# Two passes over 403 edge groups instead of 404, in a two-layer graph network

### What is the reference?

```python
agg_sum = segment_sum(x[src], dst)                    # pass 1
out1 = batch_norm(x @ W_self1 + (agg_sum / deg) @ W_neigh1)
agg_max = segment_max(relu(x @ W_pool + b_pool)[src], dst)   # pass 1
out2 = batch_norm(x @ W_self2 + agg_max @ W_neigh2)
x = layernorm(x + leaky_relu(out1 + out2))            # between the passes
score = exp(clip(sum_head(K[src] * Q[dst] / sqrt(12) * (edge_attr @ We + be)), -5, 5))   # pass 2
h = segment_sum(V[src] * score, dst) / (segment_sum(score, dst) + 1e-6)
x = layernorm(x + h)
```

### What was edited?

The number of groups becomes 403. The last turn has three groups and is joined with the drain, and no engine works on group 403. As the last turn is not a full one, it finishes no strip: there are 97 strips and not 98, and 236 nodes and not 174 are left to the stage after pass 1.

```diff
+GROUPS = FULL + 1
+LASTG = GROUPS - (TURNS - 1) * R
-NS = TURNS - LATE
+NS = TURNS - 1 - LATE
 REST = N - NS * SW
...
-            for p in range(peel):
+            for p in range(min(peel, turns - 1)):
...
-            last = turns - unrolled
+            last = turns - (max(unrolled, 1) if per == R else unrolled)
             if peel < last:
                 with eng.Fori(peel, last) as i:
                     turn(i, range(per), lambda r: True)
-            for p in range(last, turns):
+            final = LASTG if per == R else per
+            for p in range(last, turns - 1):
                 turn(p, range(per), lambda r: True)
-            turn(turns, range(lag), lambda r: r < 0)
+            turn(turns - 1, range(final + lag), lambda r: 0 <= (turns - 1) * per + r and r < final)
...
-            return isinstance(t, int) and not LATE <= t < TURNS, t - LATE
+            return isinstance(t, int) and not LATE <= t < TURNS - 1, t - LATE
...
-            for g in range(FULL // R * R, NG):
+            for g in range(FULL // R * R, GROUPS):
...
-                for r in range(R):
+                for r in range(LASTG):
                     gather(TURNS - 1, r)
...
-            for at in range(late_step(TURNS, 2), 8 * (QUADS // 2) + 11):
+            for at in range(late_step(TURNS - 1, LASTG + 2), 8 * (QUADS // 2) + 11):
```

More of the change, by code:

```diff
@@ L506, in _ @@
             with irregular(pool):
-                pool.wait_ge(s_msg, NG + AHEAD)
+                pool.wait_ge(s_msg, GROUPS + AHEAD)
                 pool.memset(same_head, 1.0).then_inc(s_mask, 1)
@@ L631, in exp @@
                     ahead = ready(i, r + 2)
-                    act.wait_ge(s_qc, min(ahead, NG + AHEAD) if isinstance(ahead, int) else ahead)
+                    act.wait_ge(s_qc, min(ahead, GROUPS + AHEAD) if isinstance(ahead, int) else ahead)
                     scores = sc[:, r % 2, :].rearrange("p (j h) -> p j h", j=J)
@@ L836, in _ @@
             pipeline(dve, turn1, 4, peel=XTURNS + 1, between=(count_descents, count_outside, count_early))
-            dve.wait_ge(s_acc, NG + AHEAD)
-            dve.wait_ge(s_accm, NG + AHEAD)
-            dve.wait_ge(s_scan, NG + AHEAD)
+            dve.wait_ge(s_acc, GROUPS + AHEAD)
+            dve.wait_ge(s_accm, GROUPS + AHEAD)
+            dve.wait_ge(s_scan, GROUPS + AHEAD)
             with irregular(dve):
@@ L1275, in _ @@
             pipeline(pe, turn1, 3, peel=XTURNS)
-            pe.wait_ge(s_acc, NG + AHEAD)
-            pe.wait_ge(s_accm, NG + AHEAD)
+            pe.wait_ge(s_acc, GROUPS + AHEAD)
+            pe.wait_ge(s_accm, GROUPS + AHEAD)
             with irregular(pe):
@@ L1410, in _ @@
             pipeline(pe, turn2, 3, unrolled=TURNS - T0)
-            pe.wait_ge(s_ec, NG + AHEAD)
-            pe.wait_ge(s_tc, NG + AHEAD)
-            pe.wait_ge(s_acc2, NG + AHEAD)
+            pe.wait_ge(s_ec, GROUPS + AHEAD)
+            pe.wait_ge(s_tc, GROUPS + AHEAD)
+            pe.wait_ge(s_acc2, GROUPS + AHEAD)
             for h, (t0, t1) in enumerate(LAST):
```

### What did one profiled run look like?

The page is one execution under the profiler, slowest core; times in us unless marked ns, Lnnn a source line. Parts: engine busy times, 40 slices in busy tenths (PEclk is TensorE's granted clock), DMA queues, the critical chain, the costliest instruction groups (busy, mean ns, idle before and its releaser), DMA issues.

```text
span 4164.6 us, 105693 instructions
## 1 busy us (share of the span) xinstructions
PE 3761.3 (90%) x30382; PEld 3256.1 (78%) x30382; DVE 2326.0 (56%) x5943; ACT 1510.8 (36%) x4210; POOL 3074.4 (74%) x3246
## 2 busy tenths in 40 slices
PE   7988888888888888888799999999999999999998
PEld 6777777777777777777678888888888888888887
DVE  6555555555555555555645555555555555555576
ACT  4333333333333333333443333333333333333354
POOL 7777777777777777777457777777777777777775
PEclk9999999999999999999889999999999999999998
DMA  3111111111111111111134444444444444444443
GB/s 95 40 39 39 40 39 40 39 39 40 39 40 39 40 39 39 40 39 40 38 112 118 119 118 118 117 118 118 119 119 118 117 118 118 119 118 118 115 125 96
DMA packets 208849, 331.25 MB, mean 80 GB/s; under 512 B 73021, under 2 KB 156664, under 8 KB 208792
## 3 DMA queue, kind: packets, MB, share of 16 engines
q0 software_dynamic: 129040, 238.05, 23.1%
q1 hardware_dynamic: 79752, 92.49, 7.6%
HBM read 323.09 MB, written 7.22 MB: 79 GB/s over the span
## 4 chain that ended last, share of the span: by engine, by line
POOL 41%; issue 34%; PE 10%; DMA 9%; DVE 4%; POOLq 1%; ACT 0%; DVEq 0%; SPq 0%; ACTq 0%
POOL kvg L471 41%; DMA kvg<-kv_table,idx 7%; PE bank L1358 2%; PE bank L1377 1%; PE bank L1367 1%; DVE prod L1015 1%; PE bank L1394 1%; DVE msg L1039 1%; DMA kvg<-in_x_dram,idx 1%; PE bank L1197 1%; PE bank L1351 1%; PE bank L1208 1%; PE bank L1257 0%; DVE S L745 0%; PE bank L1240 0%
## 5 line engine op out<-in xcount | busy, mean ns | idle before, releaser
L471 POOL DMA_INDIRECT kvg<-kv_table,idx x1613 | 1525.2, 946 | 517.2 <-issue 467.4
L471 POOL DMA_INDIRECT kvg<-in_x_dram,idx x1613 | 1527.0, 947 | 492.4 <-issue 487.5
L762 DVE TENSOR_TENSOR_SCAN scan<-keepC,scan,bank 96x512 f32<-96x512 bf16 x404 | 515.3, 1276 | 489.4 <-PE bank L1208 489.4
L1197 PE MATMUL bank<-ident,kvg 128*96 128x128 f32 x3232 | 450.2, 283 | 222.1 <-DMA kvg<-in_x_dram,idx 212.2
L1197 PEld LDWEIGHTS bank<-ident,kvg 128*96 128x96 f32 x3232 | 365.5, 163 | 286.0 <-DMA kvg<-in_x_dram,idx 212.6
L1358 PE MATMUL bank<-ident,S 128*64 128x128 f32 x3232 | 438.4, 280 | 124.9 <-DVE S L745 122.6
L1004 DVE TENSOR_TENSOR prod<-kvg,bank 128x384 f32<-128x384 f32 x404 | 223.1, 552 | 526.6 <-DMA kvg<-kv_table,idx 394.3
L1358 PEld LDWEIGHTS bank<-ident,S 128*64 128x64 f32 x3232 | 349.1, 138 | 213.3 <-issue 213.3
L1257 PEld LDWEIGHTS bank<-S,scanE 128*96 128x96 f32 x3232 | 339.7, 166 | 217.2 <-issue 214.7
L551 ACT COPY scanE<-bank 128x384 f32<-128x384 f32 x404 | 193.1, 478 | 751.6 <-PE bank L1249 751.6
L1377 PE MATMUL bank<-qwin,scan 64*128 64x96 f32 x3232 | 461.4, 284 | 0.0
(11 more groups left out here) (163 smaller groups left out, 5117.9 us busy)
## 6 DMA issues: line engine op xcount, KB each, us to landing
ea<-in_edge_attr_dram SPq DMA_DIRECT2D x402, 192.0 KB
kvg<-in_x_dram,idx POOLq DMA_INDIRECT x1613, 2.5
kvg<-kv_table,idx POOLq DMA_INDIRECT x1613
kv_table<-stage SPq DMA_DIRECT2D x6, 672.0 KB, 3.3
xN<-in_x_dram SPq DMA_DIRECT2D x6, 336.0 KB, 3.3
out_dram<-stage SPq DMA_DIRECT2D x5, 384.0 KB
src_all<-in_src_groups_dram SPq DMA_DIRECT2D x1, 804.0 KB
stage<-in_dst_groups_dram SPq DMA_DIRECT2D x1, 804.0 KB
```

The costliest lines, as they stand in the source:

```text
L471: pool.indirect_dma_start(out=to[:, r, j, :], out_offset=None, in_=table, in_offset=bass.IndirectOffsetOnAxis(ap=idx[:, r, j:j + 1], axis= ...
L762: dve.tensor_tensor_scan(out=scan[:, r % 2, :], data0=keepC[:, r % 2, :], data1=bank[2 + r % 2][0:D, :], initial=scan[:, (r + 1) % 2, GE - ...
L1197: pe.matmul(bank[0][0:D, j:GE:J], xg[:, r, j, 0:D], ident[:, :], start=True, stop=True)
```

### How fast was the old version?

| what | value |
|---|---|
| median of three runs | 4167.25 us (4163.32 to 4170.26) |
| span of the profiled execution | 4164.6 us |
| busy: TensorE matmuls | 3761.3 us, 90% |
| busy: GpSimd | 3074.4 us, 74% |
| busy: VectorE | 2326.0 us, 56% |
| busy: ScalarE | 1510.8 us, 36% |
| gathers of pass 1, of pass 2 | 1613 each, 947 and 946 ns |
| chain that ended last | GpSimd 41%, issue 34%, TensorE 10%, DMA 9%, VectorE 4% |

### Did it help?

Run time stayed within half a per cent, down by 0.21%.

| | before | after |
|---|---|---|
| median of 16 runs | 4164.12 us (4155.37 to 4172.1) | 4154.94 us (4146.97 to 4161.49) |
| ratio, 95% interval | | 0.9979 (0.9972 to 0.9986) |
| span of the profiled execution | 4164.6 us | 4152.9 us |

The ratio stands for 8.7 us of 4164.12, with an interval from 5.8 to 11.7 us. The two profiled executions differ by 11.7 us.

The account below looks back on a forecast made before the run. GpSimd's gathers pace pass 1's steady state, but the gain lies in each pass's end, where the padded group's TensorE and VectorE step overlaps nothing: 4.9 + 4.6 - 1.0 = 8.5 us less, giving 4158.7 us, range 4152 to 4165.

Parts of the forecast that it names:

- A gather less: Steady state of pass 1: GpSimd's gathers set the pace there, and a dropped gather is worth little.
- The end of pass 1: Drain of pass 1: the padded group's step on TensorE and VectorE goes, 4.9 us less, between 4.3 and 5.4.
- The stage after pass 1: Stage wholly on the path, widened from 174 to 236 columns by strip 97: 1.0 us more, reciprocal 0.44 of it.
- The end of pass 2: Drain of pass 2, where TensorE is the limit: one step less, 4.6 us.
- The late output rows: End of pass 2: they keep their place by step and end one step before the drain does.
- The strongest way to slower: Slow TensorE near the end, about 4 us more a step, grows by five steps: 4179 us; chance of slower 0.08.

### Why was the prediction right in its time?

The prediction was 8.5 us less; measured were 8.7 us less (5.8 to 11.7). The time itself was forecast as 4158.7 us, from a median of three runs of 4167.25 us; the 16 runs of each kernel gave 4164.12 and 4154.94.

Main cause: at the end of each pass the padded group took a step of its own on TensorE behind the last real group, on the chain of waits that ended last. Without it pass 1 ends 10.2 us after TensorE starts on group 402 and not 15.7, and pass 2 ends its sums 13.5 us after the message of group 399 and not 18.4; the stage between pays back 0.8 us. With the change in pass 1 alone the first length fell to 10.0 us and the second stayed at 18.4; with the change in pass 2 alone the first stayed at 15.9 and the second fell to 13.5. The gain of pass 1 also shows in when pass 2 starts: its first one-hot comes at 2110.23 and 2111.02 us in the two profiled executions with 403 groups in pass 1, and at 2113.59 to 2116.29 us in the five with 404 and at most one gather for the padded group.

**A gather less was to be worth little.** In the trace of before, TensorE's transposes of the padded group start at 2026.61 us with no wait for data, 5.4 us after its gather's issue at 2021.22. With the padded group fetching nothing at all, pass 2 kept its length (18.8 us) and pass 1 its 4.0 us from the transposes of group 402 to those of 403. The time of that kernel, ratio 0.9987 (0.9976 to 0.9998), was a little lower all the same. Its runs had a higher mean granted clock than those of the kernel before beside them, 0.987 against 0.985, which by an estimate from all the runs goes with about 4 us; whether the gather has a part in the rest is open. With all four padded gathers the kernel took 1.0018 of the time (1.0007 to 1.0028), because both drains then waited for them. So the gather is harmless only as long as it lands ahead of the step that uses it.

**The end of pass 1 was to lose 4.9 us, between 4.3 and 5.4.** The pair of profiles has 5.49, a little above that range. On TensorE the padded step is 4.34 us (2026.61 to 2030.95), of which the strip's four matmuls take 0.34 on the chain of waits; from the next pool layer to the last add the drain is 1.15 us shorter (7.25 before, 6.10 after), more than the 0.6 allowed for it. Part of this is the clock: in the profiled run before, the last eight matmuls of the drain ran at half clock and took 1.49 us where the eight ahead took 0.89, and the last add came 0.6 us later for it. Between kernels whose last eight matmuls took 0.89 or 0.90 us the difference is 5.0 us, in two parts: with 404 groups the length was 15.0 us with the strip in the last turn and 14.0 without it, and with 403 groups and no strip 10.0, so that the strip is 1.0 and the padded group's step 4.0. But for the clock the term was right in size.

**The stage after pass 1 was to grow by 1.0 us.** It grew by 0.79. The reciprocal went from 1.24 to 1.62 us, 0.38 and not the 0.44 of a proportional share: 62 columns more cost 6.1 ns each, which leaves about 0.17 us that does not grow. The first matmul pair went from 0.90 to 1.10, 0.20 us and not 0.3. The four short VectorE operations grew by about 0.06 each, and the two aggregations lost 0.02 and 0.03, having one strip less. 1 ns a column is what these short operations take, so a column costs the reciprocal six times as much. The Trainium skill, "VectorE: DVE Perf Modes", section "Walkthrough: the 8-slice pipeline in each mode", calls Reciprocal an iterative divide with a repeat count of 8 on the first two slices; the dearer column in this trace fits that.

**The end of pass 2 was to lose one step of TensorE, 4.6 us.** This held, in amount and in mechanism. The chain of waits runs on TensorE up to the last group's transposes, in steps of 4.61 us before (4136.19 to 4140.80) and 4.60 after (4124.60 to 4129.20), and there is one such step less. Behind these transposes VectorE, ScalarE and the short aggregation hand each group to one another, and this drain kept its shape: 12.76 us to the last add before, 12.49 after. The two together are the 4.88 us from the message of group 399. The late output rows, said to end one step before the drain, did not stay wholly off the path: behind the last add VectorE waits 1.17 us for ScalarE's late rows after, and 0.46 before, and from the last add to the end of the execution are 0.21 us more.

**The strongest way to slower was that the stretch of slow TensorE near the end grows by five steps.** It did not grow in the profiled pair: before it had three slow steps, with eight matmuls at 1.94 to 1.97 us from 4099.03, and after two, with 1.94 us from 4109.80 and 1.97 from 4118.47. That the shorter stretch comes from the change is not shown. In the trace after, TensorE had waited 3.40 us for VectorE just before, and its granted clock is 0.50 of full speed, 1.2 GHz, from 4110 to 4120, and 1.00 from 4060 to 4100. The Trainium skill, "TensorE: Matmul & The Clock Gate", part 1, calls the lower clock the default and says that activity releases it; the trace agrees, with the low clock behind the wait.

That 8.5 and 8.7 lie so close is in part luck: the lengths read in the pair add up to 9.37 us (5.49 + 4.88 - 0.79 - 0.21), each of the three terms came out somewhat better than forecast, and the interval of 5.9 us cannot tell 8.5 from 9.4.

What was overlooked is the scatter. The range of 4152 to 4165 us held the median, but single runs of the kernel before went from 4149 to 4174 us, so that an effect of 5 us in one pass could not be told by 10 or 12 runs (with pass 1 alone changed: 0.9996, from 0.9983 to 1.0009). The two passes changed one at a time gain 1.7 and 3.6 us by their medians, 5.3 and not 8.7, and allowing for the clock as above brings pass 1 alone no nearer to its 4.7 us. So how the gain divides between the passes rests on the lengths in the traces; the times alone leave it open. These lengths repeat within 0.6 us where the number of groups and the clock are the same.

### What carries over to other kernels?

A padded group at the end of a software pipeline costs a full step of the engine that the chain of waits runs on there, here TensorE's 4.0 and 4.6 us, even where it brings almost no data. Where two lengths differ, look up in the chain of waits which step is gone: the distances between one engine's operations shift against each other, and can be counted so that another step seems to be the missing one. For an effect far below the scatter of whole runs, choose a fixed point just ahead of the edit and measure from it to the next fixed point in the traces of several kernels; the fixed point must not be on an engine that runs ahead. Before splitting work between a loop and the stage behind it, look at which side is on the path: here one more strip in the stage costs 0.8 us, and the same strip in the drain 1.0.

### What was not expected of the hardware?

The four gathers of the padded group, all 128 rows of each with the same index, were used only 4.6 us after the last one's issue in both passes (2025.69 to 2030.31, 4145.13 to 4149.80), where the last gather of group 402 before them was followed after 2.8 us in pass 2 (4139.93 to 4142.73). That the repeated row makes the difference was not tried, and a slow gather occurs without it too: in the kernel after, the chain of waits has one of 6.04 us, issued at 4102.70, near the end of pass 2.

Single runs differ by more than the change: before they go from 4149 to 4174 us, with a mean granted clock of 0.981 to 0.988 in 19 of these runs. The slowest two of the 19, 4173.7 and 4170.73 us, had 0.982 and 0.981, the fastest, 4155.5 us, 0.988.
